# Two groups of transposed scores, their order chosen by step

### Which function is being tuned?

```python
# first layer (causal), on layernorm(x)
attn_logits = einsum('bghnd,bmhd->bghnm', q / sqrt(8), k)
attn = softmax(where(causal, attn_logits, NEG_INF))
out = layernorm(einsum('bghnm,bmhd->bghnd', attn, v)) * ln_g + ln_b
x = x + layernorm(out @ Wo + bo)
# second layer (full), on src = layernorm(x)
scores = einsum('bhqd,bhkd->bhqk', q, k) * 8 ** -0.5
out = einsum('bhqk,bkhd->bqhd', softmax(scores), v)
y = layernorm(src + out @ Wo + bo)
h = relu(einsum('nd,edf->enf', y, W1) + b1)          # 8 experts, the best 2 weighted
ff = einsum('ne,end->nd', w, einsum('enf,efd->end', h, W2) + b2)
x = x + layernorm(layernorm(y + ff))
```

### What does the change do?

For each step the order of the two groups is now chosen. Where the side pieces that would come between them (those of t - 1) are absent or cost less than 0.5 us in the plan, the order is group 0, then group 1; else group 1, then group 0 as before. TensorE's and ScalarE's programs, their waits and the bank plan all follow that order. Nothing else is changed: the same products are made, and the banks follow the place in the order.

```diff
+def light(t):
+    return all(piece[2] not in MAKING or MAKING[piece[2]] < 0.5 for piece in side(t))
+
+def groups(t):
+    return (0, 1) if light(t - 1) else (1, 0)
...
-        banks.product(("T", t_ + 1, 1), "scalar", 2, ...)
+        banks.product(("T", t_ + 1, groups(t_ + 1)[0]), "scalar", 2, ...)
...
-        banks.product(("T", t_ + 1, 0), "scalar", 2, ...)
+        banks.product(("T", t_ + 1, groups(t_ + 1)[1]), "scalar", 2, ...)
...
-                if s == 0 and g == 1:
+                if s == 0 and g == groups(t)[0]:
                     pe.wait_ge(max_loaded[u % QRING], 16 * HG * (u // QRING + 1))
...
-                wait(pe, scalar_taken, scalar_no[("T", t, 0)] + 1)
+                wait(pe, scalar_taken, scalar_no[("T", t, groups(t)[1])] + 1)
...
                 if rows:
                     row_pair(t, 0)
                 if -1 <= t < LAST - 1:
-                    scores(t + 1, 1)
+                    scores(t + 1, groups(t + 1)[0])
                 for piece in side(t):
...
                 if -1 <= t < LAST - 1:
-                    scores(t + 1, 0)
+                    scores(t + 1, groups(t + 1)[1])
                 if rows:
                     row_pair(t, 2)
...
-                if g == 1:
+                if g == groups(t)[0]:
                     wait(act, pv_done, t - PRING + 1)
...
-                    exps(t, 1)
+                    exps(t, groups(t)[0])
                 for piece in side(t - 1):
...
-                    exps(t, 0)
+                    exps(t, groups(t)[1])
```

More of the change, by code:

```diff
@@ L270 @@
     if -1 <= t_ < LAST - 1:
-        banks.product(("T", t_ + 1, 1), "scalar", 2, 0.16 * width_of(t_ + 1) / CH, 0.2 + 0.73 * width_of(t_ + 1) / CH)
+        banks.product(("T", t_ + 1, groups(t_ + 1)[0]), "scalar", 2, 0.16 * width_of(t_ + 1) / CH, 0.2 + 0.73 * width_of(t_ + 1) / CH)
     for piece_ in side(t_):
@@ L281 @@
     if -1 <= t_ < LAST - 1:
-        banks.product(("T", t_ + 1, 0), "scalar", 2, 0.16 * width_of(t_ + 1) / CH, 0.2 + 0.73 * width_of(t_ + 1) / CH)
+        banks.product(("T", t_ + 1, groups(t_ + 1)[1]), "scalar", 2, 0.16 * width_of(t_ + 1) / CH, 0.2 + 0.73 * width_of(t_ + 1) / CH)
     if -LEAD <= t_ < LAST - LEAD:
```

### What did one profiled run look like?

How to read it: one execution, slowest core, us unless ns; L and a number is a source line. 1 busy time by engine, 2 the same in 40 slices (tenths; PEclk the granted TensorE clock), 3 DMA queues, 4 the chain that set the end, 5 groups by cost and what they waited for, 6 DMA issues and landing times. The chain is left out here.

```text
span 1681.8 us, 28390 instructions
## 1 busy us (share of the span) xinstructions
PE 1519.1 (90%) x10148; PEld 516.9 (31%) x10148; DVE 1150.8 (68%) x2727; ACT 1066.5 (63%) x1681; POOL 443.4 (26%) x940
## 2 busy tenths in 40 slices
PE   3799998999999999899899998899999998999395
PEld 2222223323221111232133333333333332344263
DVE  3856868677776666998797766789988897800110
ACT  1254656656465556867589855578888875888054
POOL 5400003301310000023053133123514133134538
PEclk8655759877575556997699979999999996999698
DMA  5310011111010000001101010001010100000000
GB/s 148 87 51 15 17 29 26 43 27 31 14 43 13 13 9 16 18 21 52 26 15 53 14 29 22 15 6 35 14 51 22 29 12 13 5 4 11 20 1 13
DMA packets 49244, 45.54 MB, mean 27 GB/s; under 512 B 19216, under 2 KB 33488, under 8 KB 49104
## 3 DMA queue, kind: packets, MB, share of 16 engines
q1 hardware_dynamic: 46272, 42.34, 9.5%
q10 hardware_dynamic: 2832, 1.40, 0.3%
HBM read 23.38 MB, written 20.19 MB: 26 GB/s over the span
## 5 line engine op out<-in xcount | busy, mean ns | idle before, releaser
L719 DVE TENSOR_REDUCE mx<-PS 128x1 f32<-128x512 f32 x1280 | 807.2, 683 | 199.7 <-PE PS L521 193.2
L914 ACT ACTIVATE PR<-PS 128x1024 f32<-128x1024 f32 (+3 forms) x648 | 595.8, 936 | 273.7 <-PE PS L537 143.1
L561 PE MATMUL PS<-PR,vsb 128*32 128x512 f32 (+3 forms) x3584 | 539.3, 680 | 0.0
L521 PE MATMUL PS<-K,Q 24*128 24x512 f16 (+3 forms) x1792 | 473.3, 427 | 48.9 <-DVE mx L719 26.1
L537 PE MATMUL PS<-Q,K 27*128 27x512 f16 (+3 forms) x1792 | 360.2, 420 | 33.9 <-DVE mx L719 11.4
L716 DVE CUSTOM_DVE_ANT_0 masked<-PS,causal 128x384 bf16<-128x384 f32 (+3 forms) x512 | 226.1, 487 | 93.2 <-PE PS L521 91.4
L521 PEld LDWEIGHTS PS<-K,Q 24*128 24x128 f16 x1792 | 108.4, 94 | 589.4 <-issue 218.3
L916 ACT ACTIVATE PR<-PS 128x512 f32<-128x512 f32 (+3 forms) x248 | 137.3, 554 | 144.6 <-PE PS L537 91.9
L1099 POOL TENSOR_TENSOR acc<-acc,ys 128x256 f32<-128x256 f32 x128 | 92.1, 728 | 287.4 <-ACT ys L991 232.7
L1028 POOL TENSOR_SCALAR nm<-nm 128x32 f32<-128x32 f32 x32 | 7.1, 221 | 554.3 <-DVE nm L723 554.3
L658 PE MATMUL PS<-w,hT 128*128 128x128 f32 x1024 | 147.1, 288 | 0.6
(11 more groups left out here) (121 smaller groups left out, 940.6 us busy)
## 6 DMA issues: line engine op xcount, KB each, us to landing
q_st<-part SPq DMA_DIRECT2D x24, 256.0 KB, 3.0
Q<-q_st SPq DMA_DIRECT2D x128, 48.0 KB
K<-k_st SPq DMA_DIRECT2D x124, 48.0 KB
k_st<-part SPq DMA_DIRECT2D x21, 256.0 KB, 3.9
o_st<-OS SPq DMA_DIRECT2D x256, 18.0 KB
oT<-o_st SPq DMA_DIRECT2D x8, 512.0 KB, 4.5
X<-in_L_attn_x_dram SPq DMA_DIRECT2D x4, 512.0 KB, 8.5
Q<-m_st SPq DMA_DIRECT2D x128, 6.0 KB
```

What stands on the lines that cost most here:

```text
L521: nc.tensor.matmul(bank[:, 0:width], q[rows, qt * P:(qt + 1) * P], k[rows, half * CH:half * CH + width], start=True, stop=True).then_inc(v ...
L561: ins = nc.tensor.matmul(PS[32 * h:32 * h + 32, AC, o:CH], vsb[j % VRING][:, kt, 9 * head:9 * head + 32], PR[t % PRING][:, h, o:CH], start ...
L719: V.tensor_reduce(top, bank[:, 0:width], AX.X, ALU.max, negate=True).then_inc(vector_taken, 1)
L914: A.activation(to[:, 2 * g:2 * g + 2, o:CH], PS[:, lo:hi + 1, o:CH], ACT.Exp).then_inc(scalar_taken, 1)
```

### How fast was the old version?

| | before |
|---|---|
| median of 3 runs | 1680.75 us (1669.93 to 1685.87) |
| profiled execution | 1683.84 us, its span 1681.8 us |
| mean granted TensorE clock | 0.811 |
| TensorE matmuls, busy | 1519.1 us (90%) |
| VectorE, busy | 1150.8 us (68%) |
| ScalarE, busy | 1066.5 us (63%) |
| row products (L521) | 473.3 us in 1792 |
| transposed scores (L537) | 360.2 us in 1792 |
| values (L561) | 539.3 us in 3584 |

### Faster or slower?

The kernel now needs 2.5% more time.

The kernel takes 1717.38 us (median of 4 runs, 1711.62 to 1735.24) against 1681.76 us before (4 runs): 1.0253 times as long, with a 95% interval of 1.017 to 1.0336. The profiled execution of after took 1735.24 us, its span 1733.3 us, at a mean granted clock of 0.780 (0.811 before). It is the slowest of the four runs; their clocks are 0.780, 0.789, 0.793 and 0.796.

What follows compares the result with a forecast made beforehand. With TensorE nearly without holes and the clock raised, VectorE's 2.48 us was to bound second-layer steps without a dear side piece. 1681 - 50 (clock) + 10 (diagonal causal steps) = about 1641 us, range 1570 to 1702.

Steps and rivals of the forecast that it cites:

- The direct price: Light steps: nothing more in the second layer; diagonal causal steps, bound by TensorE, 0.1 to 0.2 us in perhaps 70, 10 us.
- the third pass: TensorE in light second-layer steps: row pair 0, both groups, third row product take three passes instead of two, about 0.43 us extra.
- the hole before the fourth row product: Second-layer steps without a dear side piece: TensorE stands 0.35 us for VectorE; the extra pass was to fall there, costing nothing.
- The step that failed: Clock of light second-layer steps: TensorE nearly without holes, so steps go from 3.8 to 2.6 us or so, gaining about 50 us.
- the busy stretches of the trace: Stretches claimed to run at 2.4 GHz, where values take 1.07 us instead of 1.93.
- the 635 us at the low level: Time at the low clock, from the mean clock of 0.811; a quarter rising, 160 us, was to lose about 50 us.
- the strongest way to the other side: Clock unmoved, extra pass paid in causal steps and wherever the hole is too small: 0.2 us in 100 steps; slower: 0.25.

### Why was the prediction wrong?

It forecast 1641 us, faster, and the kernel takes 1717 us. The main cause of the loss: in 75 diagonal steps of the causal layer TensorE has no hole at the low clock, and there the new order makes the first scores wait for the row pair on the same rows, 0.21 us a step; this costs about 9 us at an equal clock, and with the steps so lengthened the granted clock stays low for longer, 0.7895 instead of 0.8085 on average, which costs about 24 us (an estimate: 0.019 times 1284 us, the slope of time over clock in 26 runs of the kernel before; the first mean is of four runs, and single runs of the kernel before lie between 0.780 and 0.829, so the figure is rough).

- The direct price was right in sum. Foreseen were no loss in steps of the full layer, where the third pass falls into the hole before the fourth row product, and 0.1 to 0.2 us in each causal diagonal step, 10 us in all. Measured: the full-layer steps at the low clock take 3.81 us on average before and after, although ScalarE's input comes later (1.14 instead of 0.78 us into the step); the runs of after take 9.5 us more than the kernel before takes at the same mean clock. The price a step was a little different: 0.21 us in the diagonal steps at the low clock, and under 0.05 us in those at the full clock, though the step from which the prediction read it was one at the full clock. With the new order in the 124 other steps alone the kernel took 1688 us, 1.006 times the time (1.000 to 1.0119); in the diagonal steps alone 1719 us, the whole loss.
- The step that failed is the clock. The prediction held that the busy stretches of the trace run at 2.4 GHz, that the third pass leaves TensorE nearly without holes, and that the clock therefore rises; it booked 50 us as a gain for a quarter of the 635 us at the low level. The trace of the kernel before already spoke against the first of these: from 98 to 182 us TensorE showed matmuls in 82.5 of 84 us, at a granted clock of 0.50. With the change the same causal steps show them in 374 of 384 us, at 0.58. And the change adds no column to any product: three passes instead of two are the same work spread out. In the full layer nothing moved (granted clock 0.60 over 200 us before and after), and in the causal layer, where the steps grew, it fell (0.72 to 0.58 over the same steps). The prediction named the causal steps only as a price of 10 us, never as a place where the clock is at stake; there it alternated between its two levels already before (low from 66 to 182 us, full from 182 to 206, low again from 206 to 229).
- As the strongest way to the other side the prediction named 1700 us, with the clock unmoved and the extra pass paid in 100 steps. Its mechanism, the extra pass paid in the causal steps, is a part of the measured one; what it lacked is that the clock falls with it. The range ended at 1702 us.
- That the cause is the shared rows and not the order of the groups is shown by the kernel with group 0 first and the row pairs exchanged too: 1682 us, ratio 0.999 (0.9923 to 1.0057). The Trainium skill states in "TensorE: Matmul & The Clock Gate", Part 3, that matmuls on different row groups run at the same time. The trace agrees: in a diagonal step at the low clock, scores on other rows begin 0.01 us after the row pair, on the same rows 0.19 us after it.
- That a longer step without more work in it is enough, with every product in its place, is shown by a pause: with the order of before and a wait of TensorE in the same 75 steps, which made them as long as the change does (3.72 us for one that took 3.51), the kernel took 1720 us (ratio 1.0225, 1.013 to 1.032) at a mean clock of 0.7905, 8 us more than the kernel before takes at that clock. It is the change's loss, in both of its parts.
- Open is what the clock answers to. The same 75 steps, made longer by a matmul without use (0.32 us each) in the order of before, came with a mean clock of 0.811 in four scattered runs and took 12 us more than the kernel before takes at that clock: there a longer step did not cost clock. But the same matmul in the changed kernel left the clock at 0.783 and the time at 1751 us: there the added work did not bring it back. So neither the length of the steps nor the work in them accounts for all of the runs.

### What carries over to other kernels?

Where a matmul uses a part of TensorE's rows, ask for each pair of neighbours which rows they use, and look in each stretch for a hole that could take up a lost overlap; here one order was free in 124 steps and cost in 75. Where the granted clock alternates between its levels in a stretch, allow for more than the length that is added to a step: here 9 us of longer steps came with about 24 us of lost clock, and 8 us of pauses with about 22 (an estimate: 0.017 of the clock, times 1284 us), but 12 us filled with a useless matmul came with none. Do not book a higher clock as a gain because TensorE looks fuller: before it is booked, look in the trace for full stretches at the low level. And read the clock of a change from several runs, since one kernel's own runs differ by 4%.

### What did the runs show of the hardware?

The time of one and the same kernel followed its mean granted clock closely: 26 runs of the kernel before from 1660.6 us at 0.828 to 1724.9 us at 0.780, within 2.6 us of a line, so that a kernel's loss at an equal clock can be read to about two microseconds from runs that differ among themselves by 4%. TensorE showed matmuls in 374 of 384 us at a granted clock of 0.58, and in 82.5 of 84 us at 0.50. With a pause of about 0.2 us in 75 of 448 steps the mean clock was 0.7905 (6 runs), against 0.807 in the 11 runs of the kernel before beside it. A matmul's start in the trace seems to lie before its rows are free in one place: in the full layer after, the scores are put down just after the row pair on the same rows (646.78 and 646.80), but ScalarE's start (1.14 us into the step instead of 0.78) shows that their result came 0.36 us later than with scores on other rows.
